# Graph network with two mixture-of-experts layers on one core: row statistics moved ahead of the edge lists, edge tables beside the first gathers

### What was edited?

- **Block A** takes over the statistics of X, ScalarE's normalised rows and the stores to h0_rows. VectorE builds the masks (make_masks) and runs the whole statistics loop before rows_ready; ScalarE runs roots and apply_h0 and then reverses the three lists into rows_b; TensorE begins list n when rows_f and rows_b of it are there. The comparison for the flag moves to the end of rows_ready.
- **Block C** is gone. Its tables are made inside block G, in scratch lent by the one-hot buffer O, while GpSimd gathers the first seven supers; GpSimd waits for them (s_tabled) only before super 7. GpSimd no longer waits for the column of ones.
- **Clearing of ACC** in block G goes from VectorE (memset) to ScalarE (a copy of a zero column).
- **Block E** takes over the projection weights: their loads go to ScalarE's queue at its start, the two iotas to GpSimd, A to VectorE after the first pair of tiles, TensorE's 8 products and VectorE's two copies to the end of the block.
- **Block H** keeps sums and variance, in groups of 3, 4, 7, 7, 7, 7, 7, 4, 3 tiles. VectorE's normal makes only reciprocal and shift; ScalarE writes the normalised tiles to IN (normal_in), two tiles ahead of the projection.

The diff, cut to its core:

```diff
-            def rows_ready(loc, s_rows, s_rowsf):
+            def make_masks(loc):
...
+            def rows_ready(loc, s_rows, s_rowsf):
                 loc.eng.wait_ge(s_rows, 16 * len(LISTS))
                 loc.link(nc.vector.tensor_copy(rows_f[:], rows_i[:]))
+                loc.eng.sem_inc(s_rowsf, 1)
...
-                loc.link(nc.vector.tensor_copy(rows_b[:], rows_f[:, :, :, ::-1]))
...
             def store_gaps(sp, s_rowsf, s_gaps):
-                sp.wait_ge(s_rowsf, 2)
+                sp.wait_ge(s_rowsf, 3)
...
+            def turn_lists(pe, s_rowsf, s_back, s_turned, s_copied):
                 for t in range(NTURN):
                     n, g = divmod(t, z.RG)
+                    if g == 0:
+                        pe.wait_ge(s_rowsf, (1, 1, 2)[n])
+                        pe.wait_ge(s_back, n + 1)
...
@@ block A, SyncE, ScalarE and VectorE
                         load_lists(sp, s_rows)
+                        for c in range(XCH):
+                            t0, t1 = c * UNROLL, (c + 1) * UNROLL
+                            sp.wait_ge(s_h0, t1)
+                            sp.dma_start(h0_rows[t0 * P:t1 * P, :].rearrange("(t p) d -> p t d", p=P), ACC[:, t0:t1, 0:D])\
+                                .then_inc(s_h0st, 16)
                         store_gaps(sp, s_rowsf, s_gaps)
+                        sp.wait_ge(s_h0st, 16 * XCH)
...
+                        for c in range(XCH):
+                            act.wait_ge(s_var, c + 1)
+                            ln_group_root(c * UNROLL, (c + 1) * UNROLL).then_inc(s_root, 1)
+                            if c:
+                                apply_h0(act, c - 1)
+                        apply_h0(act, XCH - 1)
+                        for n in range(len(LISTS)):
+                            act.wait_ge(s_rowsf, (1, 1, 2)[n])
+                            nc.scalar.activation(rows_b[:, n], rows_f[:, n, :, ::-1], ACT.Copy).then_inc(s_back, 1)
...
+                        make_masks(loc)
...
+                        for c in range(XCH):
+                            dve.wait_ge(s_x[c], 32 if c == XCH - 1 else 16)
...
+                        normal(XCH - 1)
                         rows_ready(loc, s_rows, s_rowsf)
...
@@ gather_supers
+                if s == ring and s_tabled is not None:
+                    pool.wait_ge(s_tabled, 1)
                 if s >= ring:
...
@@ block G
+                    nc.gpsimd.memset(zero[:], 0.0).then_inc(s_const1, 1)
...
-                    pool.wait_ge(s_ready, 1)
-                    gather_supers(pool, h0_rows, G, D, s_gath, s_item, s_seen, R0, free_l0)
+                    gather_supers(pool, h0_rows, G, D, s_gath, s_item, s_seen, R0, free_l0, s_tabled)
...
+                    act.wait_ge(s_const1, 1)
+                    nc.scalar.activation(ACC[:].rearrange("p t d -> p (t d)"),
+                                         zero[:].to_broadcast([P, NT * (D + HEADS)]), ACT.Copy).then_inc(s_cleared, 1)
...
-                    loc.link(nc.vector.memset(G[:, :, D:D + 1], 1.0))
-                    dve.sem_inc(s_ready, 1)
-                    loc.tick(nc.vector.memset(ACC[:], 0.0))
+                    dve.wait_ge(s_const1, 3)
+                    dve.wait_ge(s_d1, 1)
...
+                    dve.sem_inc(s_tabled, 1)
+
+                    loc.tick(nc.vector.memset(G[:, :, D:D + 1], 1.0))
                     loc.tick(nc.vector.tensor_copy(iota_p, iota_n[:]))
+                    dve.wait_ge(s_cleared, 1)
...
@@ block E, ScalarE
                         act.sem_inc(s_ycp, 3)
+                        act.dma_start(WpT[:], a["WpT"].rearrange("(k p) n -> p k n", p=P)).then_inc(s_w, 16)
+                        act.dma_start(att[:], a["att"].rearrange("(k p) n -> p k n", p=P)).then_inc(s_w, 16)
+                        for m in range(KD):
+                            act.dma_start(Wrow[:, m, 0:GR].rearrange("p (h c) -> p h c", c=HW)[:, :, 0:HC],
...
@@ block H
+                PG = (3, 4) + (UNROLL,) * 5 + (4, 3)
+                PF = [sum(PG[:g]) for g in range(len(PG) + 1)]
...
-                            for t in range(t0, t0 + UNROLL):
-                                if t >= INS:
-                                    dve.wait_ge(s_turned, t - INS + 1)
-                                ln_apply(IN[:, t % INS], X[:, t, :], slice(t, t + 1)).then_inc(s_in, 1)
+                            loc.link(nc.vector.scalar_tensor_tensor(out=shift[:, v], in0=mean[:, v], scalar=-1.0,
+                                                                    in1=rstd[:, v], op0=ALU.mult, op1=ALU.mult))
+                            dve.sem_inc(s_norm, 1)
...
+                        def normal_in(t):
+                            act.wait_ge(s_norm, [t < e for e in PF[1:]].index(True) + 1)
+                            if t >= INS:
+                                act.wait_ge(s_turned, t - INS + 1)
+                            nc.scalar.activation(IN[:, t % INS], X[:, t, :], ACT.Identity, bias=shift[:, t:t + 1],
+                                                 scale=rstd[:, t:t + 1]).then_inc(s_in, 1)
                         root(0)
+                        normal_in(0)
+                        normal_in(1)
                         for t in range(NT):
-                            if t % UNROLL == 0 and t + UNROLL < NT:
-                                root(t + UNROLL)
+                            if t in PF and PF.index(t) + 1 < len(PG):
+                                root(PF.index(t) + 1)
+                            if t + 2 < NT:
+                                normal_in(t + 2)
```

More of the change, by code:

```diff
@@ L313, in build, with apply_h0 @@
                 s_pool = sem("s_pool")
+                def apply_h0(act, c):
+                    act.wait_ge(s_norm, c + 1)
+                    for t in range(c * UNROLL, (c + 1) * UNROLL):
+                        nc.scalar.activation(ACC[:, t, 0:D], X[:, t, :], ACT.Identity, bias=shift[:, t:t + 1],
+                                             scale=rstd[:, t:t + 1]).then_inc(s_h0, 1)
                 with nc.Block() as block:
@@ L541, in _ @@
                             rows_ready(loc, s_rows, s_rowsf)
+                            loc.link(nc.vector.tensor_copy(rows_b[:], rows_f[:, :, :, ::-1]))
+                            dve.sem_inc(s_back, len(LISTS))
                             copy_lists(dve, s_turned, s_copied)
[L545 to L549, removed]
@@ new lines, in _ @@
+                    loc.link(nc.vector.scalar_tensor_tensor(out=w_start[0:J], in0=thr[0:J], scalar=1.0 / P,
+                                                            in1=e_end[0:J], op0=ALU.mult, op1=ALU.add))
+                    loc.tick(nc.vector.tensor_scalar(cmpw[0:J], wi[0:J], w_start[0:J, 0:1], None, ALU.is_ge))
+                    for n, ring in enumerate((R, z.R0)):
+                        loc.tick(nc.vector.tensor_scalar(cmps[0:J, n], wi[0:J, 0:NS], float(1 - ring), e_end[0:J, 0:1],
+                                                         ALU.add, ALU.is_gt))
@@ new lines, in _ @@
+                    loc.link(nc.vector.tensor_single_scalar(tile_pair[:], tile_pair[:], 1, op=ALU.arith_shift_right))
+                    loc.tick(nc.vector.tensor_copy(js[:, 0], pJ[0:1, 0:z.TABW]))
+                    loc.link(nc.vector.tensor_tensor(js[:, 1], wi[0:1], pJ[0:1, 0:z.TABW], ALU.subtract))
+                    even = lambda what, first: js[:, what, first:first + z.ITEMS - 1:2]
+                    loc.link(nc.vector.tensor_tensor(pk[:], even(1, 3), even(1, 2), ALU.subtract))
+                    for radix, digit in ((z.SRANGE, even(1, 2)), (NT, even(0, 1)), (NT, even(0, 0))):
+                        loc.link(nc.vector.scalar_tensor_tensor(out=pk[:], in0=pk[:], scalar=float(radix), in1=digit,
+                                                                op0=ALU.mult, op1=ALU.add))
@@ L1420, in _ @@
                                 mm.then_inc(s_ymm, 1)
+                        pe.wait_ge(s_A, 1)
+                        for m in range(KD):
+                            for j in range(KD):
+                                mm = nc.tensor.matmul(pW[:, m * 2 * HEADS:(m + 1) * 2 * HEADS],
+                                                      WpT[:, j, m * P:(m + 1) * P],
+                                                      A[:, j].rearrange("p c h -> p (c h)"), start=(j == 0), stop=(j == KD - 1))
+                        mm.then_inc(s_wmm, 1)
                     @block.scalar
@@ new lines, in sums, with variance, normal @@
+                            moments(t1 - 2)
+                            moments(t1 - 1)
+                        def variance(g):
+                            dve.wait_ge(s_stat, PF[g + 1])
+                            ln_group(loc, PF[g], PF[g + 1])
+                            dve.sem_inc(s_var, 1)
+                        def normal(g):
+                            dve.wait_ge(s_root, g + 1)
+                            ln_group_rstd(loc, PF[g], PF[g + 1])
+                            v = slice(PF[g], PF[g + 1])
```

(3 more changed lines are left out.)

362 lines of the change are left out of this document (148 added, 214 removed).

### What did one profiled run look like?

The page is one execution under the profiler, slowest core; times in us unless marked ns, Lnnn a source line. Parts: engine busy times, 40 slices in busy tenths (PEclk is TensorE's granted clock), DMA queues, the critical chain, the costliest instruction groups (busy, mean ns, idle before and its releaser), DMA issues. The chain is left out here.

```text
span 3560.7 us, 54707 instructions
## 1 busy us (share of the span) xinstructions
PE 2771.3 (78%) x12865; PEld 2282.5 (64%) x12866; DVE 1767.8 (50%) x4610; ACT 1149.8 (32%) x4236; POOL 1718.6 (48%) x1811
## 2 busy tenths in 40 slices
PE   1477778788887699999999445777777767768999
PEld 1356666666665488888888334555555555558888
DVE  5323455444456311111111656777777777766664
ACT  2000101000001122222222226556656556534554
POOL 0677777777772122222222037777777777500000
PEclk7688888888897799999999777888888887888999
DMA  4433333333331122212221544444444444300000
GB/s 148 124 105 111 110 109 110 114 112 109 110 110 46 71 85 81 91 60 89 100 70 59 159 123 112 110 109 110 110 110 109 110 110 110 86 23 14 17 19 21
DMA packets 157662, 328.30 MB, mean 92 GB/s; under 512 B 40129, under 2 KB 95323, under 8 KB 153356
## 3 DMA queue, kind: packets, MB, share of 16 engines
q0 software_dynamic: 85824, 236.38, 23.7%
q1 hardware_dynamic: 58816, 77.11, 6.4%
q10 hardware_dynamic: 12844, 12.82, 1.1%
HBM read 286.42 MB, written 41.86 MB: 92 GB/s over the span
## 5 line engine op out<-in xcount | busy, mean ns | idle before, releaser
L699 POOL DMA_INDIRECT G<-g_rows,srcT x784 | 742.3, 947 | 368.3 <-issue 236.7
L699 POOL DMA_INDIRECT G<-h_rows,srcT x784 | 752.8, 960 | 238.8 <-issue 237.6
L864 PE MATMUL pS<-G,O 128*128 x2336 | 565.9, 406 | 168.4 <-issue 98.2
L1789 PE MATMUL pS<-G,O 128*128 x2336 | 653.2, 446 | 37.5 <-issue 29.0
L864 PEld LDWEIGHTS pS<-G,O 128*128 128x128 f32 x2336 | 473.9, 205 | 256.8 <-issue 178.9
L1789 PEld LDWEIGHTS pS<-G,O 128*128 128x128 f32 x2336 | 507.0, 220 | 184.5 <-issue 59.1
L1858 ACT ACTIVATE G<-G 128x32 f32<-128x32 f32 x2352 | 503.1, 307 | 0.0
L1433 ACT ACTIVATE HE<-pH,b1s 128x256 f32<-128x256 f32 x432 | 204.9, 474 | 583.8 <-PE pH L1408 583.8
L1408 PE MATMUL pH<-XT,w1s 128*128 128x256 f32 x1728 | 384.5, 381 | 0.9 <-DVE XT L1448 0.9
L1418 PE MATMUL pY<-w2s,HE 128*128 128x256 f32 x1728 | 381.9, 379 | 0.0
L1340 POOL DMA_INDIRECT y_rows<-YE,yidx x108 | 109.3, 1012 | 527.7 <-DVE YE L1460 511.3
(11 more groups left out here) (306 smaller groups left out, 3337.6 us busy)
## 6 DMA issues: line engine op xcount, KB each, us to landing
w1s<-in_W_dram SPq DMA_DIRECT2D x16, 1024.0 KB, 5.0
w2s<-in_W_dram SPq DMA_DIRECT2D x16, 1024.0 KB, 7.7
G<-h_rows,srcT POOLq DMA_INDIRECT x784, 2.8
Y<-y_rows SPq DMA_DIRECT2D x49, 256.0 KB, 4.3
G<-g_rows,srcT POOLq DMA_INDIRECT x784, 2.8
g_rows<-OUT SPq DMA_DIRECT2D x49, 132.0 KB, 2.5
h_rows<-ACC SPq DMA_DIRECT2D x7, 896.0 KB, 4.0
out_dram<-X SPq DMA_DIRECT2D x48, 128.0 KB
```

The lines of the kernel that those rows point to most:

```text
L699: pool.indirect_dma_start(out=G[:, c % (ring * Q), 0:width], out_offset=None, in_=rows, in_offset=bass.IndirectOffsetOnAxis(ap=srcT[:, c:c ...
L864: mm = nc.tensor.matmul(pS[k][:, 0:W], O[:, k, q, :], G[:, bass.ds((s % R0) * Q + q, 1), :].rearrange("p a d -> p (a d)"), start=(q == 0), ...
L1789: mm = nc.tensor.matmul(pS[:, bass.ds((w % BANKS) * BANK, NR)], O[:, k, q, :], G[:, bass.ds((s % R) * Q + q, 1), 0:NR].rearrange("p a d -> ...
```

### How long did it take before?

| | us |
|---|---|
| median of 3 executions | 3563.06 (3559.85 to 3564.49) |
| profiled execution, its own time | 3562.46 |
| span from first to last instruction in it | 3560.7 |
| busy: PE / PEld | 2771.3 (78%) / 2282.5 |
| busy: DVE / ACT / POOL | 1767.8 (50%) / 1149.8 / 1718.6 |
| mean granted TensorE clock | 0.874 |

### What was expected?

Blocks have different limits: GpSimd's gathers pace G, TensorE E, and nothing steady the head. Head -38.9, block E +1.0 and block H -11.5 sum to -49.4 us, giving 3513, range 3504 to 3529.

### What happened to the run time?

The edit saved 1.4% of the run time.

The changed kernel takes 3511.19 us (median of four runs, 3509.28 to 3518.43) against 3561.45 for the kernel before, run beside it (3559.35 to 3564.49): ratio 0.9859, 95% interval 0.9848 to 0.9871. Its profiled execution took 3511.68 us with a span of 3509.9. The forecast was 3513, range 3504 to 3529.

The account below looks back on a forecast made before the run.

Parts of the forecast that it names:

- predicted first gather 64.6: Start to block G: first gather moves from 103.57 to 64.6 us, a gain of 38.9.
- VectorE paces: 8.8 + 7 x 4.13 = 37.7: Block A: VectorE starts at X's first chunk, 8.8 us, needs 4.13 a chunk, slower than chunks arrive; done at 37.7.
- The 0.5 for contention: Block A: stores to h0_rows begin while X's last chunks are still loading; 0.5 us added.
- Tables and clearing: 0 and 0: Block G: tables made beside the gathers, and ACC cleared by ScalarE, each cost 0 us.
- predicted 1.0 lost: Block E: weights' DMAs at its start delay the first product by 1.0 us, bounds 0 and 4; its end costs nothing.
- predicted 88.9: Block H: first sum to end takes 88.9 us instead of 100.4, a gain of 11.5, bounds 4 and 14.
- The last binding shift: Block H: shift of tiles 28 to 34 holds ScalarE until 59.3 us; then 23 tiles at 1.22 remain.
- the 1.5 for TensorE at its lower clock: Block H: 1.5 us added behind the last binding shift, for TensorE's lower clock after an idle stretch.
- ScalarE pacing the whole of block H: Rival, block H: ScalarE sets the pace, gain 4 us or less there, 3520 to 3524; 12%.
- X and the stores: Rival, block A: stores slow X's late chunks, statistics end 3 to 11 us later, 3516 to 3524; 6%.
- One tile at a time: Rival, block H: tiles do not overlap, 4.1 us each, block 212 us, total 3636; decides from 2.6 a tile; 2%.
- The edit does less than it says: Rival, head: reversal, list work or a seam holds the head back by half, 3530 to 3535; 5%.

Follow-up runs that it names:

- e2: Changed kernel, but GpSimd waits for the tables before its first gather; 3519.76 us.
- e8: Changed kernel with ACC cleared by VectorE behind the tables instead of by ScalarE; one run, 3511.98 us.
- e5: Changed kernel with chunks 4 to 6 of X issued from SyncE behind its wait for the lists, not from ScalarE; 3504.71 us.
- e1: Changed kernel with chunks 3 to 6 of X issued from SyncE, ahead of its wait for the lists, instead of from ScalarE; 3512.42 us.
- e3: Changed kernel with block H's normalisation back on VectorE, groups and weights as changed; 3522.17 us, block H 94.6 us.
- e6: Changed kernel with the projection weights loaded and made in block H again; one run, 3517.99 us, block H 91.6 us.
- e7: Changed kernel with block H's normalisation back on VectorE and its groups all of seven, weights still in block E; 3522.20 us, block H 96.8 us.
- e11: Changed kernel with late X chunks on SyncE, list work between the statistics, and block H's tiles 28 to 48 normalised by VectorE; 3499.82 us.
- e9: The changed kernel itself run again, unaltered, on another occasion for comparison; 3511.40 us, block H 88.9 us.

### Why was the prediction right?

*Bounds of the blocks.* As read. The gathers of block G took 989.4 us for 990.3 and waited 1.5 us for TensorE; e2 shows that their start is worth its full shift, e8 that TensorE's start, 13 us later, costs nothing.

*Head: predicted first gather 64.6, measured 68.4.* The step that failed is "VectorE paces: 8.8 + 7 x 4.13 = 37.7". The pace was right (e5 ends the statistics at 37.2), but the step let ScalarE take its roots from the start. ScalarE also issues the loads of X. I read the start of the last load and not its length, so ScalarE was busy to 19.8 us and VectorE stood 5.5. The later steps held: ScalarE trails by 6.5 (measured 49.49 - 42.96 = 6.5), the first reversal takes 0.9, from TensorE's first pass to the flag 13.7 (14.4), both seams together 2.7 (2.9), GpSimd's start 1.5 (1.7). The 0.5 for contention wasn't needed. The sum is 64.6 + 5.3 less these small surpluses. The Trainium skill (DMA: Bandwidth & Descriptors, Issuing engines are not separate DMA queues) says that issuing from several engines saves only the issuing sequencer's time and calls it usually small. The first half is what e1 shows: the transfers shared what there was. The second isn't so here: that time was the 5.5 us, and moving three loads at the right moment gained 5.3 of them (e5).

*Tables and clearing: 0 and 0.* Both shown, by e2 and e8. ScalarE cleared ACC in 10.98 (11.1 estimated).

*Block E: predicted 1.0 lost, measured 0.5* in the mean (12.2 against 11.7), and 0.05 in the profiled pair. The loss of nearer 4 us that the prediction drew from the Trainium skill (DMA: Bandwidth & Descriptors, Specifications) didn't come; how fast those short transfers ran was not looked at. The weights at the block's end cost nothing: copies over at 1936.0, and the first sum of block H starts 17.8 us behind the start of the last rows of YE, the experts' results (1934.95), 17.7 before (1972.62).

*Block H: predicted 88.9, measured 91.2, and 90.0 in the mean of seven copies.* The last binding shift was put at 59.3 with half a microsecond of load waits; it comes at 59.6 plus 0.7 to 3.3 of waits for Y (2.8 in the profile after). The 23 tiles behind it were put at 29.6 and take 28.6 to 28.8 in all seven. The mis-sized term is the wait for loads. A second term had no counterpart, the 1.5 for TensorE at its lower clock. Windows of the changed kernel up to that shift and behind it:

```profile
1952.78:2015.33 62.55, 39.80 (x164) 27.82 (x164) 56.53 (x187) 33.21 (x114) 0.00 (x0) 0.79 0.77 238
2015.33:2043.96 28.63, 27.49 (x131) 19.55 (x130) 10.84 (x41) 26.50 (x92) 0.00 (x0) 1.00 0.42 138
```

The low clock lies in the first part, where VectorE sets the time. Behind the shift the granted clock is 1.00, and the tiles take 1.24 us each, where the sum had 1.22 and the 1.5 on top.

Less such waits the block fell from 100.0 to 88.3: 4.7 of it the move to ScalarE (e3), 3.1 the weights (e6), 2.1 the groups where VectorE makes the rows (e7 less e3), which leaves 1.8 that these single profiles don't place (the parts may act together). The rule that VectorE should do multiplies and adds (the Trainium skill, ScalarE: Activation LUTs, Rules for kernel authors) has the dearer engine right, 601 ns on ScalarE against 408 on VectorE, and the conclusion wrong for the part of this block in which VectorE is late. In the last 20 us, where ScalarE is the late one, the same rule is right: e11 follows it there and gains 2.3 in its one profile.

*Rivals.* ScalarE pacing the whole of block H: no, it waited for VectorE's shifts until 2015. X and the stores: no wait for X after the first chunk, though stores ran from 25.5. One tile at a time: 28.6/23 = 1.24 us a tile, far from the 2.6 from which it decides. The edit does less than it says: the head gave 35.2 of the 38.9, not half.

*What luck there was.* In the profiled pair the head gave 3.7 us less and block H 2.3 less than forecast, block E cost 1.0 less, and 6.5 us came from stretches that the change doesn't touch, 4.0 of them in the last block, where TensorE's clock was higher. Without these the sum would have been near 3518, still in the range. The medians put the gain at 50.3, and at 48.5 in e9 (3559.93 - 3511.40); the blocks that changed give 45 of it (35 from the head, 10.4 from block H in the mean, less 0.5). The 3 to 5 us between are not placed; what the last block took in the other executions of the kernel before isn't recorded.

### What carries over to other kernels?

Give an issuing engine's queue the same entry in the timeline as its instructions: a loop of large loads on ScalarE is work of ScalarE, and the first thing that waits for one of its results waits for the loop. Spread such loads so that early data isn't made to share with late data. Which engine should do a step depends on who is late at that moment, and the answer can change within one block.

### What did the runs show of the hardware?

Issuing loads of 0.9 MB from ScalarE's queue took 1.68 us for three (e1), 6.46 for four (e5) and 15.96 for seven: about 0.56 us each for the first three, then 2.5 to 4.8 each over all runs. Their own size doesn't set it: the eighth load of the changed kernel, 0.1 MB (line 374), took 3.02 us. SyncE's queue did the same in e5, two loads in 0.4 and 0.6 us and the third in 4.5. The engine is not free in that time.

The stretch between the last gather of block G and block E, unchanged in all kernels, took 93.2 to 94.5 us in eleven executions and 96.7 to 98.0 in three (e5, e7, e9). The granted clock of TensorE was lower there in those, 0.66 to 0.68 against 0.72 to 0.74. Windows of that stretch, the changed kernel and then e9:

```profile
1057.80:1151.20 93.40, 50.49 (x222) 33.40 (x221) 65.81 (x271) 9.18 (x26) 1.15 (x2) 0.74 0.06 18
```

```profile
1057.80:1154.70 96.90, 55.50 (x225) 37.98 (x223) 66.47 (x273) 9.45 (x26) 1.12 (x2) 0.68 0.06 17
```

About the same number of passes keeps TensorE busy 5.0 us longer at a mean clock of 0.68 than at 0.74. A stretch in which TensorE has pauses can thus differ by 3 to 4 us from one execution to the next (and the last block by 6), so a difference of this size in one profile is not yet the change's.
